# A transformer block on one core: six of eight row groups are normalised inside the self-attention loop instead of ahead of it

## The chip, the core and the metric

The kernel runs on one core of a Trainium2 chip, as one program in one launch. The metric is the device time of a run in microseconds (us), as a median over runs. TensorE (PE in the profile) multiplies, VectorE (DVE), ScalarE (ACT) and GpSimd (POOL) do the rest, SyncE (SP) issues the transfers; they run side by side and wait for each other through semaphores.

## What is computed

Four batches of 1024 tokens, 256 wide, pass a self-attention, a cross attention over 64 context tokens of width 192, and a feed-forward layer. Each has 16 heads of 64 and a residual; the rows that go in are normalised and modulated by a condition vector.

```python
attn_in = _adaln(x, cond, ln1_w, ln1_b, g1_w, g1_b, b1_w, b1_b)
x = _attn(attn_in, attn_in, sa_wq, sa_wkv, sa_wo, sa_bo) + x
cross_in = _adaln(x, cond, ln1_w, ln1_b, g1_w, g1_b, b1_w, b1_b)
ctx_n = _ln(context, ca_lnc_w, ca_lnc_b)
x = _attn(cross_in, ctx_n, ca_wq, ca_wkv, ca_wo, ca_bo) + x
ffn_in = _adaln(x, cond, ln2_w, ln2_b, g2_w, g2_b, b2_w, b2_b)
h = jax.nn.gelu(ffn_in @ ff_w1 + ff_b1, approximate=False)
x = h @ ff_w2 + ff_b2 + x
```

`_adaln` is a layer norm times (1 + g) plus b, with g and b from the condition; `_attn` projects, rotates queries and keys (rotary embedding), takes a softmax and projects out.

## The kernel before

Six phases follow one another: `phase_start`, `phase_self_attention`, a projection, `phase_cross_attention`, a projection, `phase_feed_forward`. Between phases the engines meet. Products of float32 values are made as three products of high and low parts (`_hi`, `_lo`), so each modulated row is written twice: a rounded high part by ScalarE and the rest, a subtraction, by VectorE (`xt_lo`).

`phase_start` normalises the rows of all batches in eight groups of 512 (`GROUPS`, `GT` = 4 tiles of 128 rows). A group passes: transfer (SP), `statistics` (DVE), `power` and `normalised` (POOL), `turn` (PE, eight 128x128 transposes), `modulate` (ACT), `low_rows` (DVE). Among the groups the phase also computes the gates and the keys and values of the context for the cross attention: `rounds` says behind which group's turn one half of the keys or of the values comes. The keys are rotated at the end: a swap by transfer, `sine` on POOL, `cosines` and `sines` on DVE, then a store.

`phase_self_attention` runs over 32 pairs (batch by batch, eight pairs of heads in each) with a loop over t; a period has eight steps s of 128 keys each. In a step TensorE makes `scores` of the pair t, two blocks of products for the row maxima (`tops`, each read by a DVE `maxima`), `o_ps` from the probabilities of an earlier step, and one or two jobs for other pairs from the list `jobs`: projections of pair t + 2 (`proj`, `v`), a transpose of the maxima (`turn`), sums (`sum`). All jobs share one PSUM bank, `work`, so each waits in `work_read` for the reader of the one before. ACT makes the exponential of a step (`probs`), POOL adds the probabilities up (`sums`) and multiplies the swapped queries and keys by the sine (`q_rotated`, `k_rotated`), DVE does rotations, low parts and all maxima. The order on each engine is the order of the calls in its `body`. In t = -2 and -1 there are only projections and preparations for pairs 0 and 1.

`phase_cross_attention` swaps query rows by transfer (`ca_q_swapped`) for a rotation on POOL; its SP queue is one list in program order. `phase_feed_forward` starts with the split of two weights into high and low parts.

## Time and profile before

| | us |
|---|---|
| median of 3 runs | 2361.28 (2355.34 to 2364.29) |
| profiled execution, its own time | 2355.79 |
| its span | 2354.0 |
| `phase_start` | 0 to 82.7 |
| self-attention, first exponential at 147.4 | 82.7 to 1651.7 |
| cross attention | 1774.7 to 2034 |
| feed forward | 2152.9 to 2354 |

TensorE is busy for 92% of the span, VectorE 64%, GpSimd 73%, ScalarE 47%. These are averages over stages of very different kind: a stage is read by the engine that has no idle time in it, or, where there is none, by the chain of waits that ends it.

### The profile page before, as it was taken

The page shows a single profiled execution, that of the slowest core. Times are in us where ns is not written, and L with a number is a line of the kernel's source. Part 1 is how long each engine was busy: PE and PEld are TensorE (multiplying, and loading weights), DVE is VectorE, ACT ScalarE, POOL GpSimd, SP SyncE. Part 2 cuts the span into 40 slices and gives each one's busy share as a digit, 9 for nine tenths or more (in the row PEclk, how much of TensorE's full clock was granted, in tenths as well). Part 3 has the DMA queues.
Part 4 walks back from the last instruction along what each step waited for, and adds up shares of the span by engine and source line. Part 5 has one row for each costly group of instructions (what it writes and reads, how often), then busy time and mean ns, then how long its engine had stood idle before and what let it go on. Part 6 is the DMA issues. An engine that isn't in the chain of part 4 may idle for free. (4 is left out here: it accounts for less than half of the span.)

```text
span 2354.0 us, 34988 instructions
## 1 busy us (share of the span) xinstructions
PE 2172.8 (92%) x13356; PEld 1443.3 (61%) x13356; DVE 1517.6 (64%) x1749; ACT 1108.1 (47%) x1115; POOL 1723.1 (73%) x784
## 2 busy tenths in 40 slices
PE   5489999999999999999999999997695999597998
PEld 4245555555555555555555555553694888597888
DVE  5476767666676667666766676671694999596322
ACT  4234544454445444544454445443343566344544
POOL 8248888898889888988888888897355999353111
PEclk9689999999999999999999999998897999898999
DMA  4411211211121112112211121111642554541000
GB/s 140 152 59 45 86 51 64 82 63 46 64 73 63 55 63 82 56 49 74 69 55 64 58 79 54 55 37 37 223 163 100 180 173 168 189 162 36 18 27 27
DMA packets 127991, 196.62 MB, mean 84 GB/s; under 512 B 37040, under 2 KB 92080, under 8 KB 123504
## 3 DMA queue, kind: packets, MB, share of 16 engines
q1 hardware_dynamic: 127856, 194.77, 24.4%
q8 instruction: 90, 1.47, 0.3%
q14 instruction: 45, 0.37, 0.1%
HBM read 95.64 MB, written 47.71 MB: 61 GB/s over the span
## 5 line engine op out<-in xcount | busy, mean ns | idle before, releaser
L1128 POOL TENSOR_TENSOR sums<-sums,probs 128x1024 f32<-128x1024 f32 x384 | 990.9, 2580 | 174.0 <-ACT probs L925 149.0
L1016 DVE TENSOR_REDUCE maxima<-tops 128x2 f32<-128x1024 f32 x505 | 618.8, 1225 | 471.5 <-PE tops L861 468.7
L925 ACT ACTIVATE probs<-scores 128x2048 f32<-128x2048 f32 x256 | 480.5, 1877 | 506.1 <-PE scores L882 506.1
L896 PE MATMUL o_ps<-probs,v_tokens 128*64 128x512 f32 x2048 | 492.5, 602 | 0.0
L896 PEld LDWEIGHTS o_ps<-probs,v_tokens 128*64 128x64 f32 x2048 | 129.9, 136 | 251.3 <-issue 251.0
L861 PE MATMUL tops<-k_hi,q_hi 64*128 64x512 f32 x1010 | 227.7, 447 | 8.0 <-DVE maxima L1016 7.2
L878 PE MATMUL scores<-q_hi,k_hi 64*128 64x512 f32 x1024 | 202.4, 391 | 3.5 <-DVE maxima L1016 3.0
L878 PE MATMUL scores<-q_hi,k_lo 64*128 64x512 f32 x1024 | 202.4, 391 | 0.0
L878 PE MATMUL scores<-q_lo,k_hi 64*128 64x512 f32 x1024 | 201.5, 389 | 0.0
L1123 POOL TENSOR_TENSOR sums<-probs 128x1024 f32<-128x1024 f32 x64 | 154.5, 2414 | 13.2 <-ACT probs L925 13.2
L882 PE MATMUL scores<-neg_max,fold_ones 64*128 64x512 f32 x1024 | 160.8, 391 | 0.0
L861 PEld LDWEIGHTS tops<-k_hi,q_hi 64*128 64x128 f32 x1010 | 95.3, 185 | 87.7 <-issue 44.2
L811 PE MATMUL work<-xt_hi,wqk_hi 128*128 128x512 f32 x256 | 117.4, 459 | 30.1 <-DVE wqk_lo L1057 20.0
L1647 POOL TENSOR_TENSOR ff_x_bias<-x_rows,ff_bias 128x256 f32<-128x256 f32 x32 | 27.8, 900 | 159.1 <-DVE ff_out_sb L1724 152.9
L811 PEld LDWEIGHTS work<-xt_hi,wqk_hi 128*128 128x128 f32 x256 | 49.6, 194 | 137.4 <-issue 94.3
L1715 DVE TENSOR_TENSOR ff_h_lo<-ff_hidden,ff_h_hi 128x512 fp32r<-128x512 f32 x64 | 44.3, 692 | 133.2 <-ACT ff_h_hi L1663 133.2
L1116 POOL TENSOR_TENSOR k_rotated<-k_rotated,sin 128x1024 f32<-128x1024 f32 x32 | 105.5, 3297 | 13.2 <-DMA k_rotated<-k_rows 13.2
L882 PEld LDWEIGHTS scores<-neg_max,fold_ones 64*128 64x128 f32 x1024 | 97.1, 186 | 21.5
L878 PEld LDWEIGHTS scores<-q_lo,k_hi 64*128 64x128 f32 x1024 | 96.5, 184 | 21.9
L878 PEld LDWEIGHTS scores<-q_hi,k_lo 64*128 64x128 f32 x1024 | 96.3, 184 | 22.1
L878 PEld LDWEIGHTS scores<-q_hi,k_hi 64*128 64x128 f32 x1024 | 96.8, 185 | 19.6 <-ACT probs L925 3.8
L1116 POOL TENSOR_TENSOR q_rotated<-q_rotated,sin 128x1024 f32<-128x1024 f32 x32 | 76.2, 2382 | 41.8 <-DMA q_rotated<-q_rows 41.8
(188 smaller groups left out, 4730.5 us busy)
## 6 DMA issues: line engine op xcount, KB each, us to landing
q_rotated<-q_rows SPq DMA_DIRECT2D x64, 256.0 KB, 2.3
k_rotated<-k_rows SPq DMA_DIRECT2D x64, 256.0 KB, 2.6
divisor<-inv_d SPq DMA_DIRECT2D x64, 256.0 KB, 3.9
o_self<-o_raw SPq DMA_DIRECT2D x32, 512.0 KB, 2.9
po_o_raw<-o_self SPq DMA_DIRECT2D x16, 1024.0 KB, 4.8
ca_q_swapped<-ca_q_rows SPq DMA_DIRECT2D x64, 256.0 KB, 2.4
o_cross<-ca_o_sb SPq DMA_DIRECT2D x32, 512.0 KB, 3.1
pc_o_raw<-o_cross SPq DMA_DIRECT2D x16, 1024.0 KB, 4.8
```

The costliest lines, as they stand in the source:

```text
L811: mm = nc.tensor.matmul(work[:], w[:, k, zz], x[:, k, first:first + HALF], start=(m == 0), stop=(m == len(steps) - 1))
L861: mm = nc.tensor.matmul(scan_bank(p, n)[:, h], q_hi[pu][head[h], qt * P:(qt + 1) * P], k_hi[pu][head[h], half(j)], start=True, stop=True)
L878: nc.tensor.matmul(scores[:, j, h], k[head[h], keys], q[head[h], half(hf)], start=(m == 0), stop=False)
L882: mm = nc.tensor.matmul(scores[:, j, h], fold[head[h]], neg[hf][head[h]], start=False, stop=True)
L896: mm = nc.tensor.matmul(o_ps[head[h]], tokens[:, 2 * kp + j, dims], probs[s % 2][:, j, h], start=(s % 4 == 0 and j == 0), stop=(s % 4 == 3 ...
L925: nc.scalar.activation(probs[s % 2][:], scores[:], ACT.Exp, scale=SCALE).then_inc(s_exp.sem, 1)
L1016: nc.vector.tensor_reduce(maxima[:, qt // 4, j, :, qt % 4:qt % 4 + 1], scan_bank(p, n), AX.X, ALU.max) \
L1116: nc.gpsimd.tensor_tensor(z_rot[n][:], z_rot[n][:], sin[:], ALU.mult).then_inc(s_sin.sem, 1)
L1123: nc.gpsimd.tensor_tensor(sums[hf][:], probs[s % 2][:, 0], probs[s % 2][:, 1], ALU.add) \
L1128: nc.gpsimd.tensor_tensor(sums[hf][:], sums[hf][:], probs[s % 2][:, j], ALU.add) \
L1647: nc.gpsimd.tensor_tensor(x_bias[:, j], src, bias_row[:], ALU.add).then_inc(s_xb.sem, 1)
L1715: nc.vector.tensor_tensor(h_lo[:, i % ring], hidden[:, i % ring], as_f32(h_hi[:, i % ring]), ALU.subtract).then_inc(s_lo.sem, 1)
```

## The change

`phase_start` keeps only the two groups of batch 0. The context's transposes, keys and values come earlier, all of them behind or around these two groups; group 1 is normalised on ACT (from a `shift` = -mean x rstd that DVE makes). SP loads the first context weights ahead of the second group of rows, and at the end the rotation tables and the first weights of the self-attention (`ahead`), which the next phase no longer loads.

The other 3072 rows become 12 chunks of 256, chunk c in the periods t = c and c + 1 of the self-attention. Projections of pair 8, 16, 24 wait for the chunks of their batch. For pair 0 the four projections go into the four banks of `scores`, without a wait for the shared bank; the low parts of pair 0 and the rotations of pair 1 move from DVE to POOL.

In the cross attention SP issues one key and value load instead of three ahead of the first swap, and the weights of the next phase in step 2 of the loop. In the feed forward TensorE starts when the first weight is split and waits for the second before the first product that uses it.

```diff
 phase_start, PE:
-                for g in range(GROUPS):
-                    turn(g)
...
-                    for part, n in rounds.get(g, ()):
-                        (keys if part == "k" else values)(n)
...
+                turn(0)
+                pe.wait_ge(c_low, 2)
+                keys(0)
+                turn(1)
+                keys(1)
+                values(0)
+                values(1)
 phase_start, SP:
+                sp.dma_start(w_raw[:, 0], io["w_ctx"][0].rearrange("p k z r m -> p (k z r m)")).then_inc(s_w[0], 16)
                 load_x(1)
...
+                ahead.load(sp)
...
-                for g in range(3, GROUPS):
-                    load_x(g)
 phase_self_attention, jobs:
-        jobs = (("proj", 0, 2), ("turn", 1, 0), ("sum", 1, -1), ("proj", 1, 2), ("proj", 2, 2), ("proj", 3, 2),
+        jobs = (("proj", 0, 2), ("rows", 1, -1), ("turn", 1, 0), ("sum", 1, -1), ("proj", 1, 2), ("proj", 2, 2), ("proj", 3, 2),
                 ("turn", 0, 1), ("v", 0, 2), ("sum", 0, 0), ("v", 1, 2))
-        early = {2: 2, 7: 8}
+        early = {1: 1, 2: 3, 7: 9}
...
+        def proj_bank(p, i):
+            return scores[:, i // 2, i % 2] if p == 0 else work[:]
 PE:
+                def turn_rows(c):
+                    after(pe, s_xn, c, 2)
+                    for k in range(KD):
+                        for j in range(2):
+                            mm = nc.tensor.transpose(work[:, k * CHUNK + j * P:k * CHUNK + (j + 1) * P],
+                                                     xn[:, j, k * P:(k + 1) * P], keep.ident[:])
+                    mm.then_inc(s_turned.sem, 1)
 ACT, behind exp(t, s):
+                        if s == 1 and here("rows", t - 1):
+                            modulate(t - 1)
+                        if s == 3 and here("rows", t - 1):
+                            high_rows(t - 1)
+                        if s == 5 and here("rows", t):
+                            normalised(t)
 DVE, between top(t, s, 0) and top(t, s, 1):
-                        if s == 1 and real(t + 1):
+                        if s == 1 and real(t + 1) and t >= 0:
                             low(0, t + 1, 1 - u)
+                        if s == 2 and here("rows", t):
+                            statistics(t)
...
+                        if s == 4 and here("rows", t):
+                            shifted(t)
+                        if s == 4 and here("rows", t - 1):
+                            low_rows(t - 1)
-                        if s == 5 and real(t + 2):
+                        if s == 5 and real(t + 2) and t != -1:
                             rope_add(0, t + 2)
 POOL:
+                        if t == -1 and s in (1, 3):
+                            first_low(s // 2)
+                        if s == 3 and here("rows", t):
+                            power(t)
...
+                        if t == -1 and s in (5, 7):
+                            second_rope(s // 2 - 2)
 phase_cross_attention, SP:
-                for t in range(3):
-                    load(t)
-                next_weights.load(sp)
+                load(0)
                 for t in steps:
+                    if t == 2:
+                        next_weights.load(sp)
...
+                    if t == -2:
+                        weights(1)
+                    if t in (-2, -1):
+                        load(t + 3)
 phase_feed_forward, PE:
-                pe.wait_ge(s_w_hi, 2)
-                pe.wait_ge(s_w_lo, 2)
...
+                        if first and i == skew:
+                            pe.wait_ge(s_w_hi, 2)
+                            pe.wait_ge(s_w_lo, 2)
...
+                pe.wait_ge(s_w_hi, 1)
+                pe.wait_ge(s_w_lo, 1)
```

TensorE's order in step 1 of the period t = 6 of the self-attention, before (`tops` are the products for the maxima, `o_ps` those with the probabilities):

```order
L882 MATMUL scores<-neg_max,fold_ones 128x512 x4
L861 MATMUL tops<-k_hi,q_hi 128x512 x2
L896 MATMUL o_ps<-probs,v_tokens 64x512 x4
L843 MATMUL work<-ident_sb,row_max 128x128
L861 MATMUL tops<-k_hi,q_hi 128x512 x2
```

and after the change:

```order
L922 MATMUL scores<-neg_max,fold_ones 128x512 x4
L901 MATMUL tops<-k_hi,q_hi 128x512 x2
L862 MATMUL work<-ident_sb,n_xn 128x128 x4
L936 MATMUL o_ps<-probs,v_tokens 64x512 x4
L883 MATMUL work<-ident_sb,row_max 128x128
L901 MATMUL tops<-k_hi,q_hi 128x512 x2
```

The four transposes of rows into `work` stand ahead of `o_ps`, and the transpose of `row_max`, which writes the same bank, follows behind.

VectorE's order in the steps 3 and 4 of the same period, before, from the first maximum of step 3 to the first of step 5:

```order
L1016 TENSOR_REDUCE maxima<-tops 128x2
L1043 TENSOR_TENSOR k_lo<-k_rotated,k_hi 128x1024
L1016 TENSOR_REDUCE maxima<-tops 128x2
L1033 TENSOR_TENSOR k_cos<-work,cos 128x512
L1048 RECIPROCAL compact_sums<-compact_sums 128x16
L1016 TENSOR_REDUCE maxima<-tops 128x2 x2
L1033 TENSOR_TENSOR k_cos<-work,cos 128x512
L1021 TENSOR_REDUCE row_max<-maxima 128x2x4
L1016 TENSOR_REDUCE maxima<-tops 128x2
```

and after:

```order
L1084 TENSOR_REDUCE maxima<-tops 128x2
L1111 TENSOR_TENSOR k_lo<-k_rotated,k_hi 128x1024
L1084 TENSOR_REDUCE maxima<-tops 128x2
L1101 TENSOR_TENSOR k_cos<-work,first_cos 128x512
L1116 RECIPROCAL compact_sums<-compact_sums 128x16
L1084 TENSOR_REDUCE maxima<-tops 128x2
L1148 SCALAR_TENSOR_TENSOR n_shift<-n_moments,n_rstd 128x2
L1153 TENSOR_TENSOR xt_lo<-n_y,xt_hi 128x2x256
L1084 TENSOR_REDUCE maxima<-tops 128x2
L1101 TENSOR_TENSOR k_cos<-work,first_cos 128x512
L1089 TENSOR_REDUCE row_max<-maxima 128x2x4
L1084 TENSOR_REDUCE maxima<-tops 128x2
```

`n_shift` and `xt_lo` stand between the two maxima of step 4; the rows around them are as before. In the same way two `BN_STATS`, two `BN_AGGR` and one `TENSOR_SCALAR` stand between those of step 2.

SyncE's order at the start of the cross attention, before, from the second key and value load to the first swaps (two weights, the tables and the first load stand ahead of it):

```order
L1396 DMA ca_keys<-k_ctx 64x64
L1397 DMA ca_values<-v_ctx 64x2x64
L1396 DMA ca_keys<-k_ctx 64x64
L1397 DMA ca_values<-v_ctx 64x2x64
L1396 DMA ca_keys<-k_ctx 64x64
L1397 DMA ca_values<-v_ctx 64x2x64
L1396 DMA ca_keys<-k_ctx 64x64
L1397 DMA ca_values<-v_ctx 64x2x64
L156 DMA pc_w_raw<-in_ca_wo 128x8x256
L156 DMA pc_bias<-in_ca_bo 128x256
L1413 DMA ca_q_swapped<-ca_q_rows 64x1024 x4
L1390 DMA ca_w_raw<-in_w_cross 128x256
```

and after, from the first weights on:

```order
L1512 DMA ca_w_raw<-in_w_cross 128x256
L1524 DMA ca_cos<-in_cos 128x1024
L1524 DMA ca_sin<-in_sin 128x1024
L1518 DMA ca_keys<-k_ctx 64x64
L1519 DMA ca_values<-v_ctx 64x2x64
L1518 DMA ca_keys<-k_ctx 64x64
L1519 DMA ca_values<-v_ctx 64x2x64
L1534 DMA ca_q_swapped<-ca_q_rows 64x1024 x2
L1512 DMA ca_w_raw<-in_w_cross 128x256
L1518 DMA ca_keys<-k_ctx 64x64
L1519 DMA ca_values<-v_ctx 64x2x64
```

Two key and value loads, the second weights and `pc_w_raw` no longer stand ahead of the first swap of the query rows.

## Rows read from the trace of the kernel before

**Rows 1.** Stretches: length; busy (count) of PE, PEld, DVE, ACT, POOL; granted clock; DMA.
```profile
0.00:82.70 82.70, 40.94 (x172) 30.88 (x172) 47.34 (x135) 36.97 (x59) 59.59 (x48) 0.91 0.47 144
82.70:113.50 30.80, 16.73 (x54) 11.34 (x54) 7.64 (x13) 7.41 (x12) 4.75 (x2) 0.63 0.49 171
113.50:147.40 33.90, 21.86 (x89) 13.90 (x89) 24.52 (x25) 4.90 (x9) 5.24 (x2) 0.73 0.15 55
901.50:948.30 46.80, 46.80 (x284) 26.34 (x282) 31.15 (x30) 22.67 (x21) 41.33 (x17) 1.00 0.18 61
```

**Rows 2.** Groups from 0 to 190: busy us, mean ns of one, idle before.
```profile
L354 POOL TENSOR_SCALAR n_xn<-x_first,n_moments,n_rstd 128x256 f32<-128x256 f32 x32 | 42.5, 1340 | 0.8
...
L546 DVE TENSOR_TENSOR cx_v<-cx_v_ps,cx_v 64x256 fp32r<-64x256 f32 x16 | 6.8, 422 | 2.0 <-ACT cx_v L467 1.6
...
L540 DVE TENSOR_TENSOR cx_w_lo<-cx_w_raw,cx_w_hi 128x2048 fp32r<-128x2048 f32 x2 | 4.6, 2290 | 0.9 <-ACT cx_w_hi L455 0.9
```

**Rows 3.** Order of time in the first phase: start, duration.
```profile
11.56 1.41 DVE L494 BATCH_NORM_STATS2 n_stats<-x_first 128x6 f32<-128x256 f32 x4 [3.85 <-DMA x_first<-in_x]
...
22.47 0.58 ACT L479 ACTIVATE cx_y<-cx_turned,cx_shift,cx_scale 128x256 f32<-128x256 f32 x1
...
40.65 0.56 PE L410 MATMUL cx_k_ps<-cx_y_hi,cx_w_hi 128*128 128x256 f32 x1
...
48.12 1.97 PE L392 MATMUL n_turned<-ident_sb,n_xn 128*128 128x128 f32 x8
...
54.54 0.36 PE L410 MATMUL cx_k_ps<-cx_y_hi,cx_w_hi 128*128 128x256 f32 x1
...
58.89 1.09 PE L392 MATMUL n_turned<-ident_sb,n_xn 128*128 128x128 f32 x8
...
76.62 1.65 SPq L338 DMA_DIRECT2D k_ctx<-cx_k_rows  x1
82.74 0.34 SPq L705 DMA_DIRECT2D wqk_raw<-in_w_qk  x1
```

**Rows 4.** Order of time from the first projections to the first keys.
```profile
93.36 0.80 PE L811 MATMUL work<-xt_hi,wqk_hi 128*128 128x512 f32 x1 [3.43 <-DVE q_cos L1033]
...
105.00 0.60 ACT L931 ACTIVATE k_rows<-work 128x512 f32<-128x512 f32 x1 [3.74 <-PE work L811]
...
112.40 1.06 ACT L957 ACTIVATE k_hi<-k_rotated 128x1024 fp32r<-128x1024 f32 x1 [1.32 <-DVE k_rotated L1039]
```

**Rows 5.** Order of time in step 1 of a period of the loop.
```profile
860.60 1.88 ACT L925 ACTIVATE probs<-scores 128x2048 f32<-128x2048 f32 x1 [1.69 <-PE scores L882]
...
862.59 0.33 PE L843 MATMUL work<-ident_sb,row_max 128*128 128x128 f32 x1
```

**Rows 6.** Order of time in step 4 of the same period.
```profile
878.26 1.23 DVE L1016 TENSOR_REDUCE maxima<-tops 128x2 f32<-128x1024 f32 x1
...
879.30 2.38 POOL L1116 TENSOR_TENSOR q_rotated<-q_rotated,sin 128x1024 f32<-128x1024 f32 x1
...
881.65 2.40 POOL L1123 TENSOR_TENSOR sums<-probs 128x1024 f32<-128x1024 f32 x1
...
882.12 1.23 DVE L1016 TENSOR_REDUCE maxima<-tops 128x2 f32<-128x1024 f32 x1 [2.63 <-PE tops L861]
```

**Rows 7.** Order of time in step 7 of an early period.
```profile
330.11 8.48 POOL L1128 TENSOR_TENSOR sums<-sums,probs 128x1024 f32<-128x1024 f32 x3
...
331.52 1.50 DVE L1057 TENSOR_TENSOR wqk_lo<-wqk_raw,wqk_hi 128x512 fp32r<-128x512 f32 x1
...
332.94 3.42 DVE L1039 TENSOR_TENSOR k_rotated<-k_rotated,k_cos 128x1024 f32<-128x1024 f32 x1
```

**Rows 8.** Order of time at the start of the cross attention.
```profile
1790.18 3.04 SPq L1413 DMA_DIRECT2D ca_q_swapped<-ca_q_rows  x4
...
1797.02 2.34 POOL L1441 TENSOR_TENSOR ca_q_swapped<-ca_q_swapped,ca_sin 128x1024 f32<-128x1024 f32 x1 [19.07 <-DMA ca_q_swapped<-ca_q_rows]
```

**Rows 9.** Order of time at the start of the feed forward.
```profile
2154.87 5.27 DVE L1711 TENSOR_TENSOR ff_w_lo<-ff_w_raw,ff_w_hi 128x2048 fp32r<-128x2048 f32 x2 [2.31 <-ACT ff_w_hi L1653]
```

More of the change, by code:

```diff
@@ L366, in _ @@
                 nc.gpsimd.tensor_tensor(c_rstd[:], c_var_eps[:], minus_half[:, 0:ct], ALU.pow).then_inc(c_rs, 1)
-                for g in range(1, GROUPS):
-                    power(g)
-                    normalised(g)
-                pool.wait_ge(c_cs, 32)
+                power(1)
+                pool.wait_ge(ahead.loaded, ahead.total)
                 sine(0)
@@ new lines, in _ @@
+                for j in range(ct):
+                    nc.vector.tensor_scalar(c_xn[:, j], c_rows[:, j], c_moments[:, j, 0:1], c_rstd[:, j:j + 1],
+                                            ALU.subtract, ALU.mult).then_inc(c_norm, 1)
+                after(dve, s_rstd, 1, 1)
+                nc.vector.scalar_tensor_tensor(out=shift[:], in0=moments[1][:, :, 0], scalar=-1.0, in1=rstd[1][:],
+                                               op0=ALU.mult, op1=ALU.mult).then_inc(s_shift, 1)
+                low_weights(0)
@@ L588, in _, with phase_self_attention @@
                 cosines(1)
                 sines(1)
-def phase_self_attention(nc, io, keep, sem, o_dram, wqk_split, wv_split):
+    later = lambda c, groups: Counter(c.sem, c.per, c.step, c.start + groups * c.per * c.step)
+    keep.rows = ([later(c, 1) for c in s_x],
+                 *(later(c, 2) for c in (s_stat, s_mom, s_var, s_rstd, s_xn, s_turned, s_mod, s_lo)))
+def phase_self_attention(nc, io, keep, sem, o_dram, wqk_split, wv_split, ahead):
     with ExitStack() as ctx:
@@ L675, in work_read @@
                 kind, i, ahead = jobs[n]
-                if real(t + ahead):
+                if here(kind, t + ahead) and (kind != "proj" or t + ahead):
                     break
-            after(eng, {"proj": s_cos, "v": s_vread, "turn": s_neg, "sum": s_sread}[kind], t + ahead, i + 1)
+            after(eng, {"proj": s_cos, "v": s_vread, "turn": s_neg, "sum": s_sread, "rows": s_mod}[kind], t + ahead, i + 1)
         first_scans = 2 * KT - 2
+        def proj_bank(p, i):
+            return scores[:, i // 2, i % 2] if p == 0 else work[:]
         def scan_bank(p, n):
@@ L833, in job @@
                     p = t + ahead
-                    if not real(p):
+                    if not here(kind, p):
+                        return
+                    if kind == "proj" and p == 0:
+                        projection(i, p)
                         return
@@ L1140, in _ @@
                 run(body)
+        for c, more in ((keep.norm_counters.var, chunks // 2), (keep.norm_counters.rstd, chunks // 2),
+                        (keep.norm_counters.mod, chunks)):
+            c.start += more
 def project_weights(sb, sem, name, io, wo, bias):
```

247 lines of the change are left out of this document (157 added, 90 removed).

## The prediction

> **What bounds the kernel now.** I first cut the span into its stages, with the busy time of each engine in each [rows 1]. In one period of the self-attention loop (the stretch from 901.5 to 948.3, one pair of heads) TensorE is busy 46.80 of 46.80 us, while VectorE has 31.15, GpSimd 41.33 and ScalarE 22.67. So what is added there to TensorE's own stream costs time in full, and what is added to the other engines costs nothing as long as it lies in their gaps. The three stretches ahead of the loop are the opposite: TensorE is busy 40.94 of 82.70, 16.73 of 30.80 and 21.86 of 33.90 us. There a chain of waits sets the end. These three make 147.4 us, and a thing that shortens their chains shortens the kernel.
>
> Then I asked who makes the first stretch so long. The groups of instructions say GpSimd: 32 normalisations of 1.34 us, 42.5 us in all, nearly without idle time, and TensorE's turns wait for them [rows 2]. In order of time [rows 3], the first key product starts at 40.65, the second round of keys ends at 58.89, the store of the last keys is issued at 76.62, and the next phase starts only at 82.74, when the store has landed. The reader is to see that the work of the context, which needs no row of x, stands behind row groups because TensorE and VectorE take them in turn.
>
> **The change part by part.**
>
> *The first phase.* Six of eight row groups leave it. I follow the context's chain in the new order. The second group of rows now lands behind the first 1 MB of context weights, so its statistics, at 11.56 before [rows 3], start later; in the trace these two transfers end 2.4 us apart, so about 14.0. Statistics take 1.4 [rows 3] and half a microsecond for the moments, the two normalisations of the context 0.7, and the weights' low parts, now ahead of the gates on VectorE, 2.3 [rows 2]; with the gates (2.5, as before) and the low parts of the context rows (0.9) the first key product can start near 22.8, against 40.65. Behind it: keys(0), between 4.4 us (the second round, 54.54 to 58.89) and 7.5 us (the first, 40.65 to 48.12) [rows 3]. Its surroundings are those of the first, a TensorE with much idle time ahead of it, so I take 7.5; then turn(1) 2.0, keys(1) 4.4, the first half of values 1.9, the low parts of the values 16 x 0.42 = 6.8 on VectorE [rows 2], two products and two sums of the rotation 4 x 1.22 = 4.9, and the store as before, 82.74 - 76.62 = 6.1 [rows 3]. 22.8 + 7.5 + 2.0 + 4.4 + 1.9 + 6.8 + 4.9 + 6.1 = 56.4, with half a microsecond for waits 57. The term is -25.7, with -21 (slow products in every round, a later second group) and -28 (fast ones everywhere) as its ends.
>
> *The way into the loop.* Before, the four projections of the first pair share one bank and each waits for its reader: the second starts at 93.36 after 3.43 us of idle TensorE, the last copy of keys is taken at 105.00, and the high part of the keys starts at 112.40 and ends at 113.46 [rows 4]. The last copy to that end is 8.46 us, a chain through a transfer, GpSimd and VectorE that stays. Afterwards tables and weights are already there and the projections go into four banks: TensorE starts about 1.9 us into the phase, four projections of 2.55 end 12.1 later, and 8.5 more give 20.8 against 30.7, a term of -10 (-8 to -12). The low parts of pair 0 and two rotations of pair 1 go from VectorE, which is busy 24.52 of 33.90 us up to the first exponential [rows 1], to GpSimd, busy 5.24 there. Two rotations are 2 x 1.22: -2.4, with 0 and -5 as ends.
>
> *The loop.* TensorE gets four turns at step 1 of twelve periods, t = 1 to 12, and the turn of the maxima now waits until ScalarE has read them. In the period of the trace the exponential of step 1 starts at 860.60 and lasts 1.88, the turn stands at 862.59 [rows 5]. The two modulations queue behind the exponential, start at about 862.37 and, at 0.58 each (22.47 in [rows 3], the same operation on the same size) with the second 0.45 behind the first, as there, end at 863.40, so the turn comes at about 863.5: 0.9 later, and all of TensorE behind it. The floor is the four turns alone, 0.55, since eight took 1.09 at their fastest (58.89 in [rows 3]); the ceiling 1.2. Twelve times 0.9 is +10.8 (7 to 14).
>
> VectorE gets statistics in step 2 (about 1.2 us, where it idles 3.50 us), a product of 128x2 and a low part of 128x512 in step 4, GpSimd a power of 0.7 to 1.0 us ahead of the sums of step 3, where it idles 1.1 us, ScalarE 0.6 us in step 3 and 0.9 us in step 5. All of these lie beside TensorE's stream and cost nothing themselves. The exception can be step 4. There VectorE idles 2.63 us up to its second maximum at 882.12, but GpSimd runs the sine product from 879.30 and the sum from 881.65, nearly without a gap [rows 6]. An operation with two inputs in SBUF is not independent of that: the low part of the weights (128x512, 0.69 elsewhere) took 1.50, and the rotation behind it (128x1024, 1.22 elsewhere) 3.42 us, while GpSimd ran its sums back to back [rows 7]. So VectorE's product, ready at 879.49, would wait until the sine ends, about 881.6, and take 0.1; then the low part and GpSimd's sum ask at the same time. If the low part goes first, the second maximum starts at about 882.3, inside the 0.4 us that TensorE has in hand there. If the sum goes first, it starts at about 884.5, and TensorE stands for 2.0 us. The power can push GpSimd back by some 0.3 us; then the first product is through before the sine, and the low part waits for one instruction at most. I take the low part going first, with 0.2 us per period for the small slips: 11 x 0.2 = +2 (0 to 22).
>
> By the Trainium skill's page "SBUF — State Buffer", section "Who interferes with whom", a VectorE instruction with two SBUF inputs and a GpSimd instruction that reads SBUF shut each other out for a whole instruction, and who issues first has it. The trace agrees [rows 7], with 1.50 for 0.69 and 3.42 for 1.22; the page speaks against step 4 as the place for the new pair, and by it alone the cost could be anything between 0 and the full 2.0 per period, as worked out above.
>
> *Cross attention and feed forward.* The swap of the first query rows was issued at 1790.18, behind three loads, the second weights and 1.1 MB for the next phase; GpSimd waited for it until 1797.02 [rows 8]. Now only one load stands ahead: issue at about 1786.4, when the rows are copied, and landing some 3 us later, -7.5. In return the 1.1 MB go ahead of the swap of a later step, which has under 1 us in hand; at the 2.4 us per MB of the first phase that is up to 3 us late, so -4.5 (-7.5 to 0). In the feed forward TensorE needed both weights' low parts, two of 2.64 us from 2154.87 on [rows 9], and now one: -2.6; the second is due two tiles later and is hidden by their products.
>
> *Sum.* -25.7 - 10 - 2.4 + 10.8 + 2 - 4.5 - 2.6 = -32.4. The profiled execution took 2355.8 us (span 2354.0), 5.5 below the median of the three runs, 2361.3. From its own time the sum gives 2323.4, from the median 2328.9; the forecast is for a median: 2329.
>
> **The rivals.**
>
> *The lock of step 4 (2349).* The pair of VectorE operations falls on either side of the sine product and the sum goes first, each period, 11 times 2.0 us more: +22 instead of +2. For it: the early period, in which the second of two such operations lost to a sum that was already asking [rows 7]. Against it: the first of the new pair is 128x2 and short, so that the sum has hardly come when the second asks. This is the case in which the page named above decides the time.
>
> *The first phase saves less, or the swap gives nothing (2340).* If keys and values run at the slow products throughout and the later low parts wait for them, the first phase ends at 61 to 62 and the swap gains nothing: +4.7 and +4.5, some +11 with the upper end of the loop's term. For it: TensorE is little used there, and the two rounds of keys in the trace differ by 3 us.
>
> *Slower (2377).* The lock does not end with step 4. A second maximum that is 2.0 us late pushes the query rotation of step 5, which has two SBUF inputs as well, behind the next sum, and step 5's second maximum goes with it: as the rotation in the early period lost, 3.42 - 1.22 = 2.2 us more [rows 7]. With the 0.9 of the turn that is 5.1 us per period, +61 against gains of 45.2: 16 slower. It decides from 45.2 / 12 = 3.8 us per period on. Against it: GpSimd has 5.5 us free in a period [rows 1], most of it ahead of the sums that wait for an exponential, so the rotation mostly gets through.
>
> *The change does nothing (2356 to 2366).* The rows could be moved without a shorter first phase, if the context's chain bound it. It does not: its parts, above, add up to 57.
>
> **How the numbers follow.** A measurement of this kernel tells about 0.5%, 11.8 us, from no change; faster thus means below 2349.5. The likeliest case, 2329, gets 0.55, with its own range 2316 to 2341 from the ends of the terms (not all at once); a smaller gain 0.12; the lock 0.24, half of it on either side of 2349.5; slower 0.06; nothing 0.03. Faster: 0.55 + 0.12 + 0.12 = 0.79. Same: 0.12 + 0.03 = 0.15. Slower: 0.06. The range from 2310 to 2351 leaves out the slower and the idle case and a little at the low end, where all gains reach their ends.
>
> **What the profile would show.** The start of the self-attention at 57 (55 to 62), the high part of the first keys ending 21 us later, the first exponential at about 109.5 instead of 147.4. In periods 1 to 12 a length of 47.7 to 48.0 instead of 46.8, with TensorE's idle time put down to the modulations, and from period 13 on 46.8 again. The second maximum of step 4 no later than 4.1 us after the first began; 6 us there means the lock. The swap of the cross attention landing near 1789.5 minus the shift. Wrong would be the forecast if the twelve periods came out at over 49 us, or the first phase ended beyond 65.

## The result, and the profile after

The changed kernel takes 2334.7 us (2329.4 to 2341.5, six runs), against 2358.8 (2355.3 to 2364.3, six runs with the earlier three): a ratio of 0.9897, 95% interval 0.9877 to 0.9917. That is 24 us saved; forecast were 32.4 (2329, from a median before of 2361.3). Its profiled execution took 2332.9 us with a span of 2331.0, 23.0 less than the span before.

The stages of the two profiled executions, read from the starts and ends of the instructions at their borders, against the terms of the sum:

| stage | before | after | difference | forecast |
|---|---|---|---|---|
| first phase, to the first memory fill of the next | 82.8 | 64.7 | -18.1 | -25.7 |
| from there to the end of the first keys' high part | 30.6 | 21.5 | -9.1 | -10 |
| from there to the first exponential | 33.9 | 31.4 | -2.5 | -2.4 |
| first to last exponential | 1477.6 | 1491.5 | +13.9 | +12.8 |
| cross attention and second projection | 378.3 | 373.7 | -4.6 | -4.5 |
| feed forward | 201.1 | 198.6 | -2.5 | -2.6 |

In this execution five of six terms came out within 1.1 us, and the first is short by 7.6. The time inside the loop agrees in sum, but not in its parts, as the experiments show.

The same view as in [rows 1], for the three stretches ahead of the loop, a period without a disturbance (t = 10) and one with it (t = 9); columns are length, busy time with count of PE, PEld, DVE, ACT, POOL, then granted clock and transfers:

```profile
0.00:64.70 64.70, 39.14 (x124) 28.84 (x124) 27.13 (x71) 22.92 (x40) 12.75 (x15) 1.00 0.48 159
64.70:86.20 21.50, 14.17 (x54) 11.01 (x54) 11.87 (x13) 7.19 (x12) 8.04 (x3) 0.91 0.51 183
86.20:117.60 31.40, 22.62 (x89) 14.39 (x89) 20.16 (x21) 4.92 (x8) 11.81 (x5) 0.68 0.16 59
602.16:649.82 47.66, 47.46 (x288) 26.75 (x286) 36.74 (x37) 25.09 (x25) 39.27 (x17) 1.00 0.21 66
550.82:602.16 51.34, 49.28 (x288) 27.32 (x286) 37.80 (x37) 25.09 (x25) 44.89 (x19) 0.97 0.21 64
```

GpSimd is no longer what fills the first phase: 12.75 us busy instead of 59.59. The undisturbed period is 47.66 long, 0.85 more than the 46.81 between the same exponentials before; the other is 51.34 long with the same work.

The first phase, which answers to [rows 3] (start and duration):

```profile
23.46 0.58 PE L403 MATMUL cx_k_ps<-cx_y_hi,cx_w_hi 128*128 128x256 f32 x1 [3.24 <-DVE cx_y_lo L574]
...
30.96 1.97 PE L385 MATMUL n_turned<-ident_sb,n_xn 128*128 128x128 f32 x8
32.58 0.56 PE L403 MATMUL cx_k_ps<-cx_y_hi,cx_w_hi 128*128 128x256 f32 x1
...
40.05 0.79 PE L414 MATMUL cx_v_ps<-cx_w_hi,cx_y_hi 128*128 128x512 f32 x1
...
52.52 0.62 PE L414 MATMUL cx_v_ps<-cx_w_lo,cx_y_hi 64*128 64x512 f32 x1
```

The first key product starts at 23.46 (forecast 22.8). But the second round of keys takes as long as the first (32.58 to 40.05, 7.5 us), where [rows 3] had 4.4, and the values run on to 53.1. TensorE has hardly a gap between 23.46 and 46.4, and all of it goes at the slow pace. The 1.00 that the first row above shows for the clock is no measurement here: the first record of the clock in this trace lies at 72.2 us, and what stands ahead of it counts as 1.00. In e10, the changed kernel once more, the clock is recorded from 20.9 us on. Its second round, of the same length, has 0.50 (1.2 GHz), and the fast second round of e2 has 1.00 (2.4 GHz):

```profile
32.13:39.60 7.47, 7.47 (x26) 5.68 (x24) 1.38 (x2) 2.98 (x5) 2.49 (x1) 0.50 0.18 70
32.00:36.15 4.15, 4.15 (x25) 3.08 (x23) 1.38 (x2) 2.67 (x5) 1.68 (x1) 1.00 0.31 125
```

So the slow pace is that of the lower clock.

Step 4 of the period t = 9, which answers to [rows 6]:

```profile
575.27 1.23 DVE L1084 TENSOR_REDUCE maxima<-tops 128x2 f32<-128x1024 f32 x1
576.34 2.38 POOL L1219 TENSOR_TENSOR q_rotated<-q_rotated,first_sin 128x1024 f32<-128x1024 f32 x1
576.42 2.32 DVE L1148 SCALAR_TENSOR_TENSOR n_shift<-n_moments,n_rstd 128x2 f32<-128x2 f32 x1
...
578.66 2.96 DVE L1153 TENSOR_TENSOR xt_lo<-n_y,xt_hi 128x512 fp32r<-128x512 f32 x1
578.68 2.39 POOL L1236 TENSOR_TENSOR sums<-probs 128x1024 f32<-128x1024 f32 x1
...
581.55 1.21 DVE L1084 TENSOR_REDUCE maxima<-tops 128x2 f32<-128x1024 f32 x1
...
582.81 0.49 PE L901 MATMUL tops<-k_hi,q_hi 64*128 64x512 f32 x2 [1.86 <-DVE maxima L1084]
```

and of the period t = 10:

```profile
627.66 2.38 POOL L1219 TENSOR_TENSOR q_rotated<-q_rotated,first_sin 128x1024 f32<-128x1024 f32 x1
627.76 2.30 DVE L1148 SCALAR_TENSOR_TENSOR n_shift<-n_moments,n_rstd 128x2 f32<-128x2 f32 x1
629.99 0.68 DVE L1153 TENSOR_TENSOR xt_lo<-n_y,xt_hi 128x512 fp32r<-128x512 f32 x1
630.01 2.91 POOL L1236 TENSOR_TENSOR sums<-probs 128x1024 f32<-128x1024 f32 x1
630.59 1.21 DVE L1084 TENSOR_REDUCE maxima<-tops 128x2 f32<-128x1024 f32 x1
```

In both, the small product `n_shift` (0.15 us of work) sits through the whole sine product, and `xt_lo` is recorded 0.02 us ahead of GpSimd's sum. Once it goes first (0.68, and the sum takes 2.91), once the sum does (2.39, and `xt_lo` takes 2.96); then the second maximum comes 2.3 us later and TensorE waits 1.86. The next exponentials are late by 2.1 us, or by 3.7 where TensorE's products behind the wait run at the slow pace as well (in the period 9 the granted clock is 0.50 from 584.2 to 587.6). In this execution the periods 5 and 9 were hit.

The swap of the cross attention, which answers to [rows 8], and the start of the feed forward, [rows 9]:

```profile
1770.09 1.15 SPq L1534 DMA_DIRECT2D ca_q_swapped<-ca_q_rows  x2
...
1773.13 2.36 POOL L1566 TENSOR_TENSOR ca_q_swapped<-ca_q_swapped,ca_sin 128x1024 f32<-128x1024 f32 x1 [10.84 <-DMA ca_q_swapped<-ca_q_rows]
```

```profile
2134.31 5.28 DVE L1839 TENSOR_TENSOR ff_w_lo<-ff_w_raw,ff_w_hi 128x2048 fp32r<-128x2048 f32 x2 [2.31 <-ACT ff_w_hi L1778]
...
2136.95 0.76 PE L1799 MATMUL ff_h_ps<-xt_hi,ff_w_hi 128*128 128x512 f32 x1 [7.71 <-DVE ff_w_lo L1839]
```

The sine product starts 14.4 us behind the first load of its phase instead of 22.3, and TensorE starts the feed forward when half of the 5.28 us of low parts is done.

### The profile page after: what moved, and what is told of

It reads as the page before. It is cut to its first block and busy times, and to the rows that moved or that the text cites. A ratio compares the mean times of both kernels' runs of the same rounds, so it can differ in the third digit from the quotient of the medians.

```text
span 2331.0 us, 35084 instructions
## 1 busy us (share of the span) xinstructions
PE 2179.4 (93%) x13356; PEld 1447.6 (62%) x13356; DVE 1564.3 (67%) x1764; ACT 1122.7 (48%) x1155; POOL 1700.2 (73%) x767
## 5 line engine op out<-in xcount | busy, mean ns | idle before, releaser
L838 PE MATMUL work<-xt_hi,wqk_hi 128*128 128x512 f32 x248 | 111.2, 448 | 6.8 <-DVE wqk_lo L1125 3.4
L922 PEld LDWEIGHTS scores<-neg_max,fold_ones 64*128 64x128 f32 x1024 | 97.0, 185 | 21.5
L1219 POOL TENSOR_TENSOR k_rotated<-k_rotated,first_sin 128x1024 f32<-128x1024 f32 x32 | 103.6, 3237 | 4.7 <-DMA k_rotated<-k_rows 4.7
L1386 PE MATMUL po_acc<-po_w_hi,po_o_hi 128*128 128x256 f32 x256 | 73.7, 288 | 29.0 <-ACT po_o_hi L1359 29.0
```

The costliest lines, as they stand in the source:

```text
L838: mm = nc.tensor.matmul(proj_bank(p, i), w[:, k, zz], x[:, k, first:first + HALF], start=(m == 0), stop=(m == len(steps) - 1))
L922: mm = nc.tensor.matmul(scores[:, j, h], fold[head[h]], neg[hf][head[h]], start=False, stop=True)
L1219: nc.gpsimd.tensor_tensor(z_rot[n][:], z_rot[n][:], sin[:], ALU.mult).then_inc(s_sin.sem, 1)
L1386: mm = nc.tensor.matmul(acc[c][:, j], o[:, h, j * P:(j + 1) * P], w[:, h], start=(n == 0), stop=(n == len(steps) - 1))
```

## The experiments

Each run has one profiled execution, except where an interval is given. The table has its stages from the trace: the end of the first phase (the first memory fill of the next), the way to the end of the first keys' high part, the time from the first to the last exponential beyond the 1477.6 us of before, the periods of t = 1 to 11 that lost 2 us or more in step 5, the length from the start of the cross attention to that of the feed forward, and the span.

| run | first phase | to the keys | loop | long periods | cross | span |
|---|---|---|---|---|---|---|
| before | 82.8 | 30.6 | 0 | 0 | 378.3 | 2354.0 |
| changed | 64.7 | 21.5 | +13.9 | 5, 9 | 373.7 | 2331.0 |
| e1 | 64.1 | 18.8 | +24.1 | 1, 6, 7, 8, 9 | 378.5 | 2347.5 |
| e2 | 58.9 | 21.5 | +8.2 | none | 372.7 | 2320.2 |
| e3 | 59.3 | 19.3 | +20.0 | 8, 9, 10, 11 | 376.8 | 2334.9 |
| e4 | 56.9 | 19.3 | +20.9 | 1, 6, 9, 10 | 376.4 | 2333.5 |
| e5 | 64.7 | 19.3 | +5.3 | none | 372.3 | 2323.1 |
| e6 | 64.2 | 19.1 | +38.8 | 1, 3, 5 to 11 | 375.1 | 2354.9 |
| e7 | 60.2 | 21.5 | +21.3 | 6, 8, 9, 11 | 373.2 | 2335.2 |
| e8 | 57.1 | 19.3 | +8.5 | none | 373.7 | 2320.5 |
| e9 | 63.3 | 19.3 | +8.3 | none | 374.6 | 2323.7 |
| e10 (changed) | 64.3 | 19.2 | +19.9 | 6, 8, 9, 10 | 375.4 | 2337.6 |

**e1: the cross attention and the feed forward as before.** The loads go back ahead of the loop and the first products wait for both weights again.

```diff
+                weights(1)
                 sp.wait_ge(s_zero, 2 * RING)
-                load(0)
+                for t in range(3):
+                    load(t)
+                next_weights.load(sp)
                 for t in steps:
-                    if t == 2:
-                        next_weights.load(sp)
...
-                pe.wait_ge(s_w_hi, 1)
-                pe.wait_ge(s_w_lo, 1)
+                pe.wait_ge(s_w_hi, 2)
+                pe.wait_ge(s_w_lo, 2)
                 group(0, first=True)
```

> The changed kernel with the load order of the cross attention and the waits of the feed forward put back as before; the rest as changed. By the theory that the change gained there what it seems to have gained (the distance from the start of the cross attention to the first score fell by 7.8 us, of which 3.2 were given back up to the end of the second projection, and the feed forward's first product came 2.7 us earlier), the span grows by 4.6 + 2.5 = 7.1 us, the first sine product of the cross attention is again 22.3 us behind its start and the first product of the feed forward 7.3 us behind its start. By the rival that the rest of the cross attention is bound by GpSimd anyway and the start matters little there, the span grows by under 4 us.

The first sine product is 22.9 us behind the start of the cross attention, the first product of the feed forward 7.31 behind its own (4.58 in the changed kernel). From the start of the cross attention to the end of the kernel it takes 580.1 us, against 572.3 changed and 579.4 before: 7.8 for 7.1. In all ten executions with the new order the same way takes 571.9 to 576.1, so the two edits are worth 4.0 to 8.2 us. The sum's 7.1 lies in that, and the rival's under 4 is just not reached. The span as a whole grew by 16.5, but 10.2 of that is the loop, which this run left alone and in which five periods were hit.

**e2: the small product moved from step 4 to step 5.**

```diff
-                        if s == 4 and here("rows", t):
-                            shifted(t)
                         if s == 4 and here("rows", t - 1):
                             low_rows(t - 1)
+                        if s == 5 and here("rows", t):
+                            shifted(t)
```

> The small product of 128x2 moves from step 4 to step 5 on VectorE, ahead of the query rotation; the low part of the rows stays in step 4, now alone. Theory of the lock: with the small product ahead of it, the low part asks at nearly the same moment as GpSimd's sum and loses to it now and then, as in the periods 5 and 9 of the profiled execution (2.96 us instead of 0.68, with 2.1 and 3.7 us of delay of the next exponential). Alone it waits for the sine product only, starts about 0.1 us ahead of its end, and no period loses: all periods from 6 to 12 take 47.66 us, and period 5 is 2.2 shorter; the loop as a whole becomes 5.8 us shorter than in that execution. Rival: the two long periods come from something else (a transfer, the waits for sums), and two or more periods are still long by 2 us or more.

No period is long, and those from 6 to 12 take 47.66 us each. Step 4 and 5 in the period t = 10 of this run:

```profile
615.74 2.39 POOL L1219 TENSOR_TENSOR q_rotated<-q_rotated,first_sin 128x1024 f32<-128x1024 f32 x1
615.84 2.84 DVE L1153 TENSOR_TENSOR xt_lo<-n_y,xt_hi 128x512 fp32r<-128x512 f32 x1
...
618.08 2.87 POOL L1236 TENSOR_TENSOR sums<-probs 128x1024 f32<-128x1024 f32 x1
...
618.60 1.21 DVE L1084 TENSOR_REDUCE maxima<-tops 128x2 f32<-128x1024 f32 x1
...
621.78 0.15 DVE L1148 SCALAR_TENSOR_TENSOR n_shift<-n_moments,n_rstd 128x2 f32<-128x2 f32 x1
```

Alone, `xt_lo` asks while the sine product runs, is through before the sum (which now takes 2.87) and ends at 618.68; the maximum follows in time. It is the same wait of 2.2 us for the sine product, without the second throw. The loop costs 8.2 instead of 13.9, as expected to 0.1.

**e3: the low parts of pair 0 back on VectorE.**

```diff
-                        if s == 1 and real(t + 1) and t >= 0:
+                        if s == 1 and real(t + 1):
                             low(0, t + 1, 1 - u)
...
-                        if s == 3 and real(t + 1) and t >= 0:
+                        if s == 3 and real(t + 1):
                             low(1, t + 1, 1 - u)
...
-                        if t == -1 and s in (1, 3):
-                            first_low(s // 2)
```

> The low parts of pair 0 go back from GpSimd to VectorE; the rotations of pair 1 stay on GpSimd. Theory of the lock: on GpSimd the low part of the queries (2.82 us from 81.19) goes ahead of VectorE's rotation of the keys, which then took 3.38 instead of 1.22 us and holds the high part of the keys, so the end of that high part comes about 2 us earlier than 21.5 us behind the start of the phase. What follows up to the first exponential (31.4 us) may grow by up to 2.4, the two low parts on VectorE. Rival: VectorE had waited for the sine product anyway (until 81.2), and the end of the high part moves by less than 0.5 us while the way to the first exponential grows.

In the changed kernel's profile the low part of the queries on GpSimd went ahead of VectorE's rotation of the keys:

```profile
78.35 2.89 POOL L1219 TENSOR_TENSOR k_rotated<-k_rotated,first_sin 128x1024 f32<-128x1024 f32 x1 [0.64 <-DMA k_rotated<-k_rows]
78.95 2.83 DVE L1125 TENSOR_TENSOR wqk_lo<-first_wqk_raw,wqk_hi 128x512 fp32r<-128x512 f32 x1
...
81.19 2.82 POOL L1223 TENSOR_TENSOR q_lo<-q_rotated,q_hi 128x1024 fp32r<-128x1024 f32 x1
81.71 3.38 DVE L1107 TENSOR_TENSOR k_rotated<-k_rotated,k_cos 128x1024 f32<-128x1024 f32 x1
```

and in e3, with the same sine product and the same wait of the weights' low part, nothing is asked for on GpSimd:

```profile
72.76 2.99 POOL L1219 TENSOR_TENSOR k_rotated<-k_rotated,first_sin 128x1024 f32<-128x1024 f32 x1 [0.54 <-DMA k_rotated<-k_rows]
73.47 2.83 DVE L1125 TENSOR_TENSOR wqk_lo<-first_wqk_raw,wqk_hi 128x512 fp32r<-128x512 f32 x1
...
76.23 1.21 DVE L1107 TENSOR_TENSOR k_rotated<-k_rotated,k_cos 128x1024 f32<-128x1024 f32 x1
```

The rotation takes 1.21 instead of 3.38, and the keys' high part ends 19.3 us into the phase instead of 21.5; from there to the first exponential it takes 31.9 instead of 31.4. But with the low parts on GpSimd the other runs ended at 18.8 to 19.3 in six executions and at 21.5 in three: this, too, is decided anew each time, and the edit only takes the worse outcome away. In the three, as in e3 (0.54), GpSimd waits 0.4 to 0.6 us for the swapped keys ahead of their sine product, and VectorE's rotation of the queries gets through before it (1.22); in the six GpSimd does not wait, and that rotation is held instead (3.27). So e3 had the case that costs 2.2 us elsewhere, and without the low part on GpSimd it cost nothing.

**e4: 16 more products ahead of the first keys.**

```diff
                 turn(0)
+                pe.wait_ge(s_whi, 1)
+                for m in range(16):
+                    nc.tensor.matmul(v_ps[0][:].rearrange("p r m -> p (r m)"), w_hi[:, 0, 0:P], w_hi[:, 0, 0:hr * P],
+                                     start=True, stop=True)
                 pe.wait_ge(c_low, 2)
```

> In the first phase TensorE makes 16 more products of 512 columns between the first turn and the first keys, into a bank that is overwritten later; their results are not used. Theory: the first phase ended 7.6 us later than forecast because all products of keys and values ran at the slow pace (24 key products in 7.5 us, not 4.4), as TensorE had just stood still. The extra products bring it to the fast pace: the 16 last up to 7 us, the keys then 4.4 us each and a half of the values 1.8 instead of 3.15, so that the phase ends 2 to 5 us earlier in spite of the 3 to 4 us that the extra work sticks out over the idle 3.2 us. Rival: the slow pace belongs to these products (their operands, or the other engines' work beside them); then the keys stay at 7.5 us and the phase ends about 3.7 us later.

```profile
19.52 4.78 PE L428 MATMUL cx_v_ps<-cx_w_hi 128*128 128x512 f32 x16
...
24.14 0.28 PE L403 MATMUL cx_k_ps<-cx_y_hi,cx_w_hi 128*128 128x256 f32 x1
...
28.41 1.09 PE L385 MATMUL n_turned<-ident_sb,n_xn 128*128 128x128 f32 x8
...
38.96 0.80 PE L414 MATMUL cx_v_ps<-cx_w_hi,cx_y_hi 128*128 128x512 f32 x1 [1.71 <-DVE cx_v L548]
```

The keys take 4.3 and 4.4 us, the eight turns 1.09 instead of 1.97, and the first two halves of the values 1.86 each; behind a wait of 1.71 us for VectorE the last two are slow again (3.2). The granted clock of this trace is 1.00 from 21.3 to 38.4, where it falls within that wait. So the rival falls: the slow pace does not belong to these products. The first phase ends at 56.9. In all runs that leave this phase alone, the pace of the second round of keys and the phase's end go together: 4.5 to 4.6 us with an end at 58.9 to 60.2 in three (e2, e3, e7), 7.5 with 63.3 to 64.7 in six. The first key product starts at 22.6 to 23.9 in all of them, without a pattern.

**e5: one modulation in place of two** (on top of e2; it leaves out the second half's own factors).

```diff
-                    for k in range(KD):
-                        nc.scalar.activation(y[:, k], work[:, k * CHUNK:(k + 1) * CHUNK], ACT.Identity,
-                                             scale=keep.mod_a[:, 0, k, one], bias=keep.mod_c[:, 0, k, one]) \
-                          .then_inc(s_mod.sem, 1)
+                    nc.scalar.activation(y[:].rearrange("p k n -> p (k n)"), work[:], ACT.Identity,
+                                         scale=keep.mod_a[:, 0, 0, one], bias=keep.mod_c[:, 0, 0, one]) \
+                      .then_inc(s_mod.sem, 2)
```

> On top of the version with the small product in step 5, the two modulations of a chunk become one over all 512 columns with the factors of the first half; the second half of the rows' columns is thus modulated with wrong factors. Theory: the 0.85 us that step 1 lost in the periods 1 to 12 are the time by which the modulations end behind TensorE's own work; two of 0.58 us, 0.45 apart, end 1.03 us behind the exponential, one of 0.77 us 0.26 earlier, so that step 1 loses 0.59 instead of 0.85. Rival: the loss is TensorE's own four turns and what stands behind them; it stays at 0.85.

Step 1 loses 0.61 us instead of 0.85 in each of the periods 1 to 12, and the periods 6 to 12 take 47.42. The 0.24 us is what the wait for the modulations added. In the changed kernel it is seen like this:

```profile
608.10 1.88 ACT L965 ACTIVATE probs<-scores 128x2048 f32<-128x2048 f32 x1 [1.69 <-PE scores L922]
...
609.87 1.02 ACT L1005 ACTIVATE n_y<-work,mod_c,mod_a 128x256 f32<-128x256 f32 x2
...
610.94 0.33 PE L883 MATMUL work<-ident_sb,row_max 128*128 128x128 f32 x1 [0.20 <-ACT n_y L1005]
```

The turn stands 2.84 us behind the start of the exponential, instead of 1.99 in [rows 5]. In e5, where the exponential of the period 10 starts at 600.66, it stands at 2.60 and TensorE has no idle time ahead of it:

```profile
601.37 1.94 PE L936 MATMUL o_ps<-probs,v_tokens 128*64 128x512 f32 x8
...
603.26 0.33 PE L883 MATMUL work<-ident_sb,row_max 128*128 128x128 f32 x1
```

The products `o_ps` start 0.71 us behind the exponential, in the changed kernel too, and 0.12 behind it before. So 0.59 of the 0.85 us is TensorE's own four turns, and the modulations, which end later, set the rest. The rival that the loss stays at 0.85 falls, but the turns are the larger part of it.

**e6: the small product of step 4 made twice.**

```diff
+                    nc.vector.scalar_tensor_tensor(out=spare[:], in0=moments[:, :, 0], scalar=-1.0, in1=rstd[:], op0=ALU.mult,
+                                                   op1=ALU.mult)
                     nc.vector.scalar_tensor_tensor(out=shift[:], in0=moments[:, :, 0], scalar=-1.0, in1=rstd[:], op0=ALU.mult,
```

> The changed kernel with the small product of 128x2 in step 4 made twice (the first into a spare tile), so that the low part behind it asks some 0.1 us later. Theory of the lock: the later it asks, the more surely GpSimd's sum is first; of the periods 1 to 11, of which two were long in the profiled execution, three to five in the runs with other edits and none without the small product, now at least 8 are long by 2.1 or 3.7 us, and the loop takes 18 to 40 us more than with the small product in step 5. Rival: what decides is when the sine product starts; then as few are long as before, two to five.

Nine of eleven periods are long, the other two (2 and 4) half a microsecond longer than in the changed kernel, and the loop costs 38.8 us, 30.6 more than in e2. The span is 2354.9: one product of 0.15 us, twelve times, takes back in this execution all that the change had gained. In one such period:

```profile
641.59 2.39 POOL L1222 TENSOR_TENSOR q_rotated<-q_rotated,first_sin 128x1024 f32<-128x1024 f32 x1
641.68 2.31 DVE L1149 SCALAR_TENSOR_TENSOR n_spare<-n_moments,n_rstd 128x2 f32<-128x2 f32 x1
643.92 2.43 DVE L1151 SCALAR_TENSOR_TENSOR n_shift<-n_moments,n_rstd 128x2 f32<-128x2 f32 x1
643.93 2.40 POOL L1239 TENSOR_TENSOR sums<-probs 128x1024 f32<-128x1024 f32 x1
646.27 0.68 DVE L1156 TENSOR_TENSOR xt_lo<-n_y,xt_hi 128x512 fp32r<-128x512 f32 x1
```

The second of VectorE's operations loses even where it is only 128x2 in size, so the size does not matter. This is so in the periods 6 to 11. In 1, 3 and 5 the second gets through (0.15) and the low part behind it, some 0.07 us later, loses (2.89). The expectation named the right count. But its reason, the later the request the surer the loss, is shown by these three periods alone: in the six others the second operation is recorded 0.06 us ahead of the end of the sine product, as `xt_lo` is in the changed kernel, and lost each time, where `xt_lo` mostly won. Why stays open.

**e7: the next weights behind the last swap.**

```diff
-                    if t == 2:
+                    if t == PAIRS - 2:
                         next_weights.load(sp)
```

> The weights of the next phase are asked for in step 30 of the cross attention, behind the last swap, instead of step 2. Theory: their 1.1 MB were what made the swaps of the steps behind them late and gave back 2.3 us between the fourth and the seventh rotation (and 0.9 more up to the end of the second projection); the distance from the start of the cross attention to the seventh rotation falls from 56.5 by about 2.3 us, and the end of the phase comes 2.3 to 3.2 us earlier. Rival: the shorter start only shifts a wait, since GpSimd is the bound of the steady part and the swaps wait for its buffers; nothing changes up to the seventh rotation, or the second projection waits for the weights at its start and gives it all back.

This theory fell. The seventh rotation starts 57.9 us behind the start of the cross attention (56.5 in the changed kernel, 55.7 to 58.2 in all others with the new order), and the stage takes 373.2 instead of 373.7. The weights are not what gives back part of the earlier start. With the weights left in step 2, e2 reaches the seventh rotation at 56.0.

**e8, e9, e10: three edits together, e2 again, and the changed kernel again**, on one chip in the same rounds. e8 joins the edits of e2, e3 and e4.

> Three edits together: the small product in step 5, the low parts of pair 0 on VectorE, 16 extra products ahead of the first keys. If what the single runs showed adds up: the loop costs 8.2 us more than before instead of 13.9 to 24 (no long period), the phase ahead of it ends near 57 instead of 59 to 65, the high part of the first keys 19.3 us behind that instead of 21.5; the span is 2316 to 2320, the time some 1.6% below before and 0.4 to 1% below the changed kernel. If the gains overlap (the chance of the fast pace in the first phase, the race for the first keys), it is no better than the version with the small product in step 5 alone.

> The version with the small product in step 5 again, now timed. Theory of the lock: no long period in any execution, so that its times lie 6 to 16 us below the changed kernel's and spread less (the rest of the spread being the pace in the first phase, 6 us): 2319 to 2327, 1.3 to 1.6% below before. Rival: the run without long periods was chance; then its times are those of the changed kernel, 2329 to 2341.

> The changed kernel itself again, on the same chip and in the same rounds as the two versions, to compare with them: 2329 to 2342 by its earlier runs, with one to five long periods in the profiled execution, at places that differ from the first one's (5 and 9).

Against 2357.4 us before (eleven runs), the changed kernel took 2339.0 (2336.3 to 2343.5; ratio 0.9921, 0.9905 to 0.9937), the version with the small product in step 5 took 2325.6 (2323.4 to 2326.1; 0.9861, 0.9842 to 0.9879), and the three edits 2321.5 (2317.1 to 2323.5; 0.9842, 0.9825 to 0.9859). Moving one instruction of 0.15 us is worth 13.4 us; the other two edits together 4 us more, with ranges that just touch. The three-edit version is the fastest, 1.6% below the kernel before. Its way from the keys to the first exponential took 33.9 us; it took 34.1 in e5, without e3's edit, and 31.0 to 31.9 in all others, so the 2 us cannot be put down to an edit. The four long periods of e10 (6, 8, 9, 10) lie at other places than the two of the first execution, but for 9.

## Why the prediction was right, and where it was not

**The bound.** The prediction was right in its bound, in five of its six terms as the profiled execution has them, and in the place of the risk. The two readings of [rows 1] held: time saved ahead of the loop is saved in full, and what the loop gets on TensorE's path it pays in each period, here 0.85 us for the 0.9 forecast, ending with period 12; from 13 on the periods are 46.81 again.

**The first phase: the step that failed.** The term of -25.7 was short in two places. The first is the pace. The sum took 7.5 us for the first round of keys and the fast pace from there on (4.4, and 1.9 for a half of the values), as in the kernel before. In the profiled execution everything ran at the slow pace: +3.1 for the second round and +1.3 for the first half of the values. Three of the nine executions without an edit there did turn fast where the sum had it, so the rate is a throw. But these three end at 58.9 to 60.2, not at 57, and the second place shows why. The sum put the low parts (6.8) and the rotation (4.9) back to back behind the first half of the values, 11.7 us. From there to the issue of the last store it took 15.3 to 15.9 us in all eleven executions, 15.9 here (43.20 to 59.12), whatever the pace of the keys. VectorE starts only when ScalarE has copied the values (1.6 us), and it waits for ScalarE twice more, as ScalarE does for TensorE:

```profile
48.08 1.78 DVE L544 TENSOR_TENSOR cx_v<-cx_v_ps,cx_v 64x256 fp32r<-64x256 f32 x4 [1.37 <-ACT cx_v L461]
...
54.80 1.78 DVE L544 TENSOR_TENSOR cx_v<-cx_v_ps,cx_v 64x256 fp32r<-64x256 f32 x4 [0.61 <-ACT cx_v L461]
...
59.12 0.36 SPq L333 DMA_DIRECT2D k_ctx<-cx_k_rows  x1
```

These hand-offs, 4.2 us, the sum did not have. The rest is small: the first key product came 0.7 late, and the other terms were together 1.4 too long. The rival with slow products throughout, 61 to 62, was named with the swap's loss as one case at 0.12, which is too little, and it lacked the hand-offs too: the slow executions end at 63.3 to 64.7. e4 shows that the pace can be had, but its end at 56.9 is near the forecast only because the first round, which the sum had slow, was fast as well.

**Into the loop.** -9.1 for -10, with the keys' high part held by the low part of the queries in this execution: the move from VectorE to GpSimd that was costed at -2.4 made a new conflict that the sum did not have, worth 2.2 us in three of nine executions. The -2.4 itself arrived, though in e5 and e8 the same way took 2 us more.

**The loop.** The 0.9 us of a period was right in size and in what ends last, the modulations; e5 shows that 0.59 of it would stay without their wait. The term of +2 for step 4 was the mis-sized one. The profiled execution paid 5.8 there in two periods and got 2.3 back, as the periods 0, 2 and 4 lost slips that they had before. So the loop's +13.9 for +12.8 is luck in part. Taking the low part first was right for nine of eleven periods in it (in two of them, 2 and 4, the small product got through ahead of the sine product, and nothing was at stake) and for six to seven in other executions (e1, e3, e4, e7, e10 had four or five long ones, a loop of +19.9 to +24.1). The lock rival had the mechanism, the place and the price of 2.0 us; it was not all or nothing but a throw per period, and e2 and e6 move it to none and to nine. A prediction with the odds of the throw in it (four of eleven periods at about 3 us, +12) would have come to 2339. That e10 measured 2339.0 is a coincidence: its first phase, too, was 7 us longer than the sum had it.

By the Trainium skill's page "SBUF — State Buffer", section "Who interferes with whom", the order of issue decides which of the two engines blocks, for a whole instruction. The traces agree that one of the two is held while the other runs, with the pairs 0.68 and 2.91 against 2.96 and 2.39 for the same two instructions; which of them issued first they do not show, since the recorded starts lie 0.02 us apart in the same order in both.

**Cross attention and feed forward.** -4.6 and -2.5 for -4.5 and -2.6, and e1 gives them back in sum. But the reason within the cross attention was wrong: the 3 us that are given back were put down to the next weights, and e7 shows that it is not they; the -4.5 is right by luck. The 3 us are lost in waits of GpSimd. Between the first and the seventh sine product it waits 2.4 us for swaps and 0.8 us for VectorE's `ca_sums`, against 0.1 in all before, and the seventh stands 39.6 us behind the first instead of 36.5. One of these waits:

```profile
1797.15 2.40 POOL L1566 TENSOR_TENSOR ca_q_swapped<-ca_q_swapped,ca_sin 128x1024 f32<-128x1024 f32 x1 [1.07 <-DMA ca_q_swapped<-ca_q_rows]
```

In e7 the waits are the same (3.3 us in sum), in e1, with the old order, 0.1. Why these swaps come late behind the shorter start stays open.

**The start of the sum.** The median before, 2361.3 of three runs, lies 2.5 us above that of six, 2358.8. From the latter the sum gives 2326.4, which is 8.3 us off and not 5.7; the nearness of 2329 is luck by that much. The parts named for the start of the keys add up to 22.3, not 22.8, and those of the way into the loop to 20.6, not 20.8; neither matters.

## What to carry to other kernels

Work that fits by its size into a gap of VectorE is not hidden if it has two inputs in SBUF and GpSimd works through the same stretch: look for which of the two asks first after the other's release, and put one such operation, not two, between two instructions of GpSimd that stand back to back. Where a few hundredths of a microsecond decide, cost a chance per iteration, and expect runs of one kernel to differ by as much as the change is worth. A chain measured at one pace of TensorE must be costed at both, since a part that moves may run at the other pace in its new place. And where work passes from TensorE through ScalarE to VectorE piece by piece, the busy time of VectorE alone is too short a term: the waits between the pieces come on top, here 4.2 us on 11.7.

## What the runs showed of the hardware beside this

In the first phase TensorE ran keys and values at the slow pace, 0.41 us for a product of 256 columns instead of 0.28, through 23 us with no gap over 0.34 us (from 23.46 to 46.4). Where the traces record the clock there, it goes with the durations. In e1, e6, e9 and e10 it rose to 1.00 at 20.5 to 20.9, fell to 0.50 at 23.9 to 24.3, behind 2.7 to 3.3 us in which TensorE stood still ahead of the first keys, and stayed there until 68 us in spite of the keys and values. In e2, e3 and e7 it rose at 31.9 to 33.2, in or just behind the turns between the two rounds, and fell at 42.1 to 43.4, behind a wait for VectorE (1.70 us in e2). In e4 and e8 16 products of 512 columns in 4.78 us filled the time in which TensorE stands still elsewhere; the clock rose at 21.3 and 21.6 and fell at 38.4 and 38.7. Why the same keys raised the clock in three executions and not in the others no run shows.

An operation of 128x2 that needs 0.15 us was recorded with 2.3 us while the sine product ran, so a long duration on VectorE can be a wait inside the instruction: the row shows no idle time ahead of it.
